# First moments and y taken from unnormalised sums in PSUM, with new orders around them, in an audio tower layer on 8 cores

**Trace summary.** The page is one execution under the profiler, slowest core; times in us unless marked ns, Lnnn a source line. Parts: engine busy times, 40 slices in busy tenths (PEclk is TensorE's granted clock), DMA queues, the critical chain, the costliest instruction groups (busy, mean ns, idle before and its releaser), DMA issues.

```text
span 48.1 us, 1091 instructions; the slowest of 8 cores (46.9 to 48.1 us)
## 1 busy us (share of the span) xinstructions
PE 40.1 (83%) x267; PEld 30.5 (63%) x267; DVE 36.0 (75%) x144; ACT 23.9 (50%) x69; POOL 12.8 (27%) x37
## 2 busy tenths in 40 slices
PE   0499999799489946999999999999999999888300
PEld 0233454278227727789997999999986999547100
DVE  0878006576799999999999998797998899961700
ACT  1900000302999993826869419899617222366200
POOL 1681000000029952144000055000000786830000
PEclk9999999999999999999999999999999999999996
DMA  0197699996000000000000000000000000000093
GB/s 0 37 227 63 176 292 297 211 254 132 26 7 7 0 14 0 0 0 0 7 0 0 0 0 0 0 0 0 14 0 0 7 0 0 7 0 0 0 365 125
DMA packets 2298, 2.73 MB, mean 57 GB/s; under 512 B 226, under 2 KB 1778, under 8 KB 2292
## 3 DMA queue, kind: packets, MB, share of 16 engines
q1 hardware_dynamic: 2260, 2.64, 21.6%
q0 software_dynamic: 32, 0.02, 1.0%
HBM read 2.07 MB, written 0.59 MB: 55 GB/s over the span
## 4 chain that ended last, share of the span: by engine, by line
PE 73%; issue 9%; DVE 7%; ACT 3%; DVEq 0%; ACTq 0%
PE psum L1021 11%; PE psum L1008 10%; PE psum L983 8%; PE psum L988 8%; PE psum L954 5%; PE psum L997 4%; PE psum L979 4%; PE psum L970 4%; PE psum L1013 3%; PE psum L1000 3%; PE psum L1003 3%; PE psum L1017 2%; DVE result L696 2%; PE psum L992 2%; PE psum L958 2%
## 5 line engine op out<-in xcount | busy, mean ns | idle before, releaser
L1021 PE MATMUL psum<-warm 128*128 128x512 bf16 x21 | 7.2, 483 | 1.8 <-DVE warm L583 1.8
L343 POOL TENSOR_TENSOR rstd<-var,minus_half 128x1 f32<-128x1 f32 x6 | 3.4, 577 | 13.9 <-DVE var L624 13.9
L1008 PE MATMUL psum<-mix,q_ch 97*128 97x224 f32 (+1 forms) x24 | 5.2, 356 | 0.1
L1021 PEld LDWEIGHTS psum<-warm 128*128 128x128 bf16 x21 | 2.2, 114 | 4.4 <-issue 3.5
L350 POOL TENSOR_TENSOR rstd<-var,minus_half 128x2 f32<-128x2 f32 (+1 forms) x4 | 2.5, 638 | 8.0 <-DVE var L675 8.0
L1008 PEld LDWEIGHTS psum<-mix,q_ch 97*128 97x128 f32 (+1 forms) x24 | 4.3, 190 | 0.4 <-issue 0.4
L983 PE MATMUL psum<-w_hi,yt 128*128 128x416 f32 x12 | 4.0, 372 | 0.0
L436 ACT ACTIVATE seg_p<-seg_p 128x192 f32<-128x192 f32 x2 | 0.7, 355 | 6.1 <-DVE seg_p L609 6.1
L988 PE MATMUL psum<-yt,w_hi 128*96 128x384 f32 x12 | 3.6, 352 | 0.1
L983 PE MATMUL psum<-w_lo,yt 128*128 128x416 f32 x9 | 3.2, 351 | 0.0
L979 PE MATMUL psum<-w_hi,yt 128*128 128x416 f32 x6 | 2.3, 378 | 1.0 <-DVE yt L630 1.0
(11 more groups left out here) (121 smaller groups left out, 107.9 us busy)
## 6 DMA issues: line engine op xcount, KB each, us to landing
x_tok<-x_tok_dram SPq DMA_DIRECT2D x2, 288.0 KB, 7.7
w_raw<-w_first_dram SPq DMA_DIRECT2D x1, 304.0 KB, 8.8
x_ch<-x_ch_dram SPq DMA_DIRECT2D x1, 288.0 KB, 7.5
out<-result SPq DMA_DIRECT2D x1, 288.0 KB, 2.5
x_ch<-x_ch_dram SPq DMA_DIRECT2D x1, 192.0 KB, 2.6
out<-result SPq DMA_DIRECT2D x1, 192.0 KB, 2.2
wp_ext<-wp_t_dram SPq DMA_DIRECT2D x1, 168.0 KB, 6.7
rest_raw<-w_second_dram SPq DMA_DIRECT2D x1, 152.0 KB, 8.6
```

What stands on the lines that cost most here:

```text
L343: nc.gpsimd.tensor_tensor(rstd1[b][:, t:t + 1], var1[b][:, t:t + 1], minus_half[:, t:t + 1], ALU.pow).then_inc(rstd1_done, 1)
L1008: last = nc.tensor.matmul(out_ps(b, t), q_ch[b][0:k, g, t * P:(t + 1) * P], mix[b][0:k, g, :], start=(g == 0), stop=(g == 1))
L1021: nc.tensor.matmul(bank(free_bank)[:, 0:4 * P].rearrange("p (r c) -> p r c", c=P), still, still.unsqueeze(1).to_broadcast([P, 4, P]), star ...
```

**Old kernel.**

| | before |
|---|---|
| time, median of 3 runs (lowest to highest) | 49.69 us (49.55 to 49.9) |
| the profiled execution | 49.66 us |
| its span, slowest core | 48.1 us (all cores: 46.9 to 48.1) |
| PE busy | 40.1 us, 83% |
| DVE busy | 36.0 us, 75% |
| ACT busy | 23.9 us, 50% |
| POOL busy | 12.8 us, 27% |
| PE share of the chain that ended last | 73% |
| fillers (L1021) | 21, 7.2 us busy, 10.7% of that chain |

**Reference program.**

```python
xs = x.reshape(B, -1, SEGMENT_SIZE, D)[:, :, ::DILATION_RATE, :]
scores = jnp.einsum('bnqd,bnkd->bnqk', xs, xs) * scale
attn = jax.nn.softmax(scores, axis=-1)
h = jnp.einsum('bnqk,bnkd->bnqd', attn, xs).reshape(B, -1, D)

kv = jnp.einsum('bhnd,bhne->bhde', k, v) / math.sqrt(D)
out = jnp.einsum('bhnd,bhde->bhne', q, kv)
h = h + (out.transpose(0, 2, 1, 3).reshape(B, N, C) @ Wp.T + bp)

all_logits = jnp.einsum('bsd,nd->bsn', _layernorm(h), weights_in)
act = jax.nn.gelu(logits, approximate=False)
h = h + jnp.einsum('bsn,nd->bsd', coeff, weights_out)
```

**Modification.** The statistics are taken from the undivided sums in PSUM, and y from them too. Dividing by z scales mean and deviation alike, so y stays the same if the variance gets EPS·z² in place of EPS: `sum_squares` makes it. h is made by ScalarE alone, behind y. std1, which later scales the router's part, is now var · rstd / z. Of the fillers 6, 4, 6, 1 and 4 in a row, 3, 0, 4, 0 and 4 stay. Rounding and repeating of the second weights lie on ScalarE alone, and GpSimd's mask is cut later, its left-over halves of the weights in the other order. The output goes out in four transfers instead of three. All copies of the values and of the keys by token lie on ScalarE, as does the second batch's mix; VectorE takes over two of four `queries_by_channel` and one copy of coefficients, GpSimd `normalise_queries(1, 0)` and the first batch's `first_steps` and `later_steps`. PSUM banks are dealt out anew. The diff's core:

```diff
             sp.dma_start(w_out[:, :], w_out_leaf).then_inc(w_out_loaded, 16)
+            sp.wait_ge(result_done_vector, 2)
+            sp.dma_start(out[:, 0, 0:NT - 1, :], result[0][:, 0:NT - 1, :]).then_inc(stored, 16)
             sp.wait_ge(result_done, 1)
-            sp.wait_ge(result_done_vector, 2)
-            sp.dma_start(out[:, 0, :, :], result[0][:, :, :]).then_inc(stored, 16)
+            sp.dma_start(out[:, 0, NT - 1, :], result[0][:, NT - 1, :]).then_inc(stored, 16)
             sp.wait_ge(result_done, 2)
             sp.wait_ge(result_done_vector, 3)
             sp.dma_start(out[:, 1, 0:NT - 1, :], result[1][:, 0:NT - 1, :]).then_inc(stored, 16)
             sp.wait_ge(result_done_vector, 4)
             sp.dma_start(out[:, 1, NT - 1, :], result[1][:, NT - 1, :]).then_inc(stored, 16)
-            sp.wait_ge(stored, 16 * 3)
+            sp.wait_ge(stored, 16 * 4)
...
+            nc.gpsimd.dma_start(w_in[:, :], w_in_leaf).then_inc(w_in_loaded, 16)
+            clear_identity()
             fill_mask()
-            pool.wait_ge(mask_filled, 1)
-            cut_mask_below()
-            clear_identity()
-            pool.wait_ge(mask_cut, 1)
-            cut_mask_above()
+            build_ones()
             pool.wait_ge(ident_cleared, 1)
             build_identity()
-            build_ones()
             pool.wait_ge(var1_done, 1)
             first_deviations(0, 0)
             pool.wait_ge(var1_done, 2)
             first_deviations(0, 1)
             pool.wait_ge(var1_done, 3)
             first_deviations(0, 2)
-            pool.wait_ge(rest_high_done, 1)
-            low_second_weights(K_COLUMNS)
+            cut_mask_below()
+            pool.wait_ge(mask_cut, 1)
+            cut_mask_above()
             pool.wait_ge(rest_high_done, 2)
             low_second_weights(QV_COLUMNS)
             pool.wait_ge(var1_done, 4)
             first_deviations(1, 0)
             pool.wait_ge(var1_done, 5)
             first_deviations(1, 1)
+            low_second_weights(K_COLUMNS)
             pool.wait_ge(var1_done, 6)
             first_deviations(1, 2)
...
+            act.wait_ge(s_shifted, 2)
+            exponentials(1)
             act.wait_ge(w_a_loaded, 16)
             round_first_weights(QV_COLUMNS)
-            act.wait_ge(s_shifted, 2)
-            exponentials(1)
-            act.wait_ge(seg_rz_done, 2)
+            act.wait_ge(w_b_loaded, 16)
+            round_second_weights(K_COLUMNS)
+            act.wait_ge(rest_loaded, 16)
+            round_rest(K_COLUMNS)
+            act.wait_ge(seg_pt_done, 2)
+            blocks(1)
+            round_rest(QV_COLUMNS)
+            act.wait_ge(y_done, 1)
+            tokens(0, 0)
+            act.wait_ge(yt_done, 1)
+            round_first(0, 0)
+            round_second(0, 0)
+            act.wait_ge(y_done, 2)
             tokens(0, 1)
+            act.wait_ge(yt_done, 2)
+            round_first(0, 1)
+            round_second(0, 1)
+            round_second_weights(QV_COLUMNS)
+            act.wait_ge(wp_router_done, 1)
+            act.wait_ge(wp_t_loaded, 16)
+            copy_projected_router()
+            repeat_second_weights(QV_COLUMNS)
+            act.wait_ge(yt_done, 3)
+            round_first(0, 2)
+            round_second(0, 2)
             act.wait_ge(seg_rz_done, 3)
             tokens(0, 2)
             round_first_weights(K_COLUMNS)
-            act.wait_ge(seg_pt_done, 2)
-            blocks(1)
-            act.wait_ge(w_b_loaded, 16)
-            act.wait_ge(rest_loaded, 16)
-            round_rest(K_COLUMNS)
-            repeat_second_weights(QV_COLUMNS)
-            round_rest(QV_COLUMNS)
-            act.wait_ge(seg_rz_done, 4)
+            act.wait_ge(y_done, 4)
             tokens(1, 0)
-            act.wait_ge(yt_done, 1)
-            round_second(0, 0)
-            round_first(0, 0)
-            act.wait_ge(seg_rz_done, 5)
-            tokens(1, 1)
-            act.wait_ge(yt_done, 2)
-            round_second(0, 1)
-            round_first(0, 1)
-            act.wait_ge(yt_done, 3)
-            round_first(0, 2)
-            round_second(0, 2)
             repeat_second_weights(K_COLUMNS)
-            act.wait_ge(wp_t_loaded, 16)
-            copy_projected_router()
-            act.wait_ge(seg_rz_done, 6)
-            tokens(1, 2)
-            round_second_weights(K_COLUMNS)
-            act.wait_ge(wp_ready, 1)
+            act.wait_ge(yt_done, 4)
+            round_first(1, 0)
             mix_bias(0)
-            mix_bias(1)
-            act.wait_ge(yt_done, 4)
             round_second(1, 0)
-            round_first(1, 0)
             act.wait_ge(q_shifted, 1)
...
-            def tokens(b, t):
-                nc.vector.tensor_scalar(h[b][:, t, :], h_ps(b, t)[:, 0:D], seg_rz[b][:, t:t + 1], None, ALU.mult).then_inc(h_copied_vector, 1)
             def first_statistics(b, t):
-                nc.vector.bn_stats(stats1[b][:, t, :], h[b][:, t, :]).then_inc(stats1_done, 1)
+                nc.vector.bn_stats(stats1[b][:, t, :], h_ps(b, t)[:, 0:D]).then_inc(stats1_done, 1)
             def first_moments(b, t):
                 nc.vector.bn_aggr(moments1[b][:, t, :], stats1[b][:, t, :]).then_inc(moments1_done, 1)
+            def sum_squares(b, t):
+                nc.vector.tensor_scalar(seg_zz[b][:, t:t + 1], h_ps(b, t)[:, D:D + 1], h_ps(b, t)[:, D:D + 1], EPS, ALU.mult, ALU.mult)
             def first_variances(b, t):
-                nc.vector.tensor_scalar(var1[b][:, t:t + 1], moments1[b][:, t, 1:2], EPS, None, ALU.add).then_inc(var1_done, 1)
+                nc.vector.tensor_scalar(var1[b][:, t:t + 1], moments1[b][:, t, 1:2], seg_zz[b][:, t:t + 1], None, ALU.add).then_inc(var1_done, 1)
             def normalise(b, t):
-                nc.vector.tensor_scalar(y[b][:, t, 0:D], h[b][:, t, :], moments1[b][:, t, 0:1], rstd1[b][:, t:t + 1],
+                nc.vector.tensor_scalar(y[b][:, t, 0:D], h_ps(b, t)[:, 0:D], moments1[b][:, t, 0:1], rstd1[b][:, t:t + 1],
                                         ALU.subtract, ALU.mult).then_inc(y_done, 1)
...
-            def mix_heads(b):
-                nc.vector.tensor_copy(mix[b][0:CH, :, :], mix_ps(b)).then_inc(mix_ready_vector, 1)
+            def scaled_variances(b):
+                nc.vector.tensor_tensor(std1[b][:, :], var1[b][:, :], seg_rz[b][:, :], ALU.mult)
             def first_spreads(b):
-                nc.vector.reciprocal(std1[b][:, :], rstd1[b][:, :])
+                nc.vector.tensor_tensor(std1[b][:, :], std1[b][:, :], rstd1[b][:, :], ALU.mult)
             def add_router(b, t):
...
             clear_warm()
-            fill_ones(1)
             mark_rows()
             query_ones(1)
+            clear_blocks(0)
+            clear_blocks(1)
+            fill_ones(1)
             clear_rest()
-            query_ones(0)
-            clear_blocks(1)
-            clear_blocks(0)
+            fill_ones(0)
             dve.wait_ge(s_done, 3)
             score_maxima(0)
             dve.wait_ge(s_max_done, 1)
...
             dve.wait_ge(s_max_done, 2)
             shift_scores(1)
             dve.wait_ge(h_done, 1)
+            first_statistics(0, 0)
+            sum_squares(0, 0)
             segment_sums(0, 0)
-            dve.wait_ge(h_done, 2)
-            segment_sums(0, 1)
-            dve.wait_ge(seg_rz_done, 1)
-            tokens(0, 0)
-            dve.wait_ge(h_done, 3)
-            segment_sums(0, 2)
-            dve.wait_ge(h_copied_vector, 1)
-            first_statistics(0, 0)
-            dve.wait_ge(h_copied, 1)
-            first_statistics(0, 1)
             dve.wait_ge(stats1_done, 1)
             first_moments(0, 0)
-            dve.wait_ge(h_copied, 2)
-            first_statistics(0, 2)
+            dve.wait_ge(h_done, 2)
+            first_statistics(0, 1)
             dve.wait_ge(moments1_done, 1)
             first_variances(0, 0)
+            sum_squares(0, 1)
+            dve.wait_ge(stats1_done, 2)
             first_moments(0, 1)
+            dve.wait_ge(h_done, 3)
+            first_statistics(0, 2)
+            dve.wait_ge(moments1_done, 2)
+            first_variances(0, 1)
+            segment_sums(0, 1)
+            sum_squares(0, 2)
             dve.wait_ge(stats1_done, 3)
             first_moments(0, 2)
-            dve.wait_ge(moments1_done, 2)
-            first_variances(0, 1)
-            low_first_weights(QV_COLUMNS)
+            dve.wait_ge(rstd1_done, 1)
+            normalise(0, 0)
             dve.wait_ge(moments1_done, 3)
             first_variances(0, 2)
-            dve.wait_ge(rstd1_done, 1)
-            normalise(0, 0)
-            dve.wait_ge(w_high_a_done, 2)
-            low_first_weights(K_COLUMNS)
-            dve.wait_ge(h_done, 4)
-            segment_sums(1, 0)
+            dve.wait_ge(w_high_a_done, 1)
+            low_first_weights(QV_COLUMNS)
             dve.wait_ge(rstd1_done, 2)
             normalise(0, 1)
-            dve.wait_ge(h_done, 5)
-            segment_sums(1, 1)
```

(182 more changed lines are left out.)

224 lines of the change are left out of this document (97 added, 127 removed).

**After the run.** Run time went up by 1.2%.

The changed kernel took 50.19 us in the median of 4 runs (50.11 to 50.29), beside 49.73 us (49.55 to 49.9, 4 runs) for the kernel before: a ratio of 1.0116, 95% interval 1.0071 to 1.0161. It is slower by 1.2%. In some executions one die runs at a lower granted clock and takes longer: ratios leave those out (tail_order's rests on the two that remain), medians in us do not, so the two can differ by some tenths of a per cent, and the profiled executions of tail_order and both_restored are among them and are read for the leaf stage alone.

What follows compares the result with a forecast made beforehand. TensorE, hardly ever idle from 24 us on, was taken to set the end, so the start of the query and value passes counted. Of 0.9 us gained there about 0.7 would last: 49.7 - 0.7 = 49.0 us, range 48.1 to 49.9.

Steps and rivals of the forecast that it cites:

- The statistics straight from PSUM: First tile, from scaling to y: without that scaling (0.42 us) and the wait for h, y comes 0.8 to 1.2 us earlier.
- The first segment products: At the start: fewer fillers help little, as the second batch's channels land at 9.5 us; shift -0.1 to +0.3 us.
- The passes begin earlier: Query and value passes: six done instead of one when repeated weights arrive near 18.6 us, second half waiting; 0.9 us gained.
- The rest of the program keeps about 0.7 us: Behind the passes: stages keep their length with TensorE hardly ever idle, so about 0.7 of 0.9 us gained lasts.
- The tail's chain: At the end: VectorE and ScalarE steps hardly get shorter, so about 0.7 of the 0.9 us gained is kept.
- The strongest rival: Before 9.5 us: half the fillers gone, TensorE slows, 1 to 1.5 us lost, 50.0 us; no chance of its own given.

Runs made afterwards that it cites:

- tail_order: The changed kernel with TensorE's order in the leaf stage put back to that of the kernel before: 50.4 us, ratio 1.0161 to the kernel before.
- both_restored: The changed kernel with TensorE's leaf-stage order of the kernel before and its 21 fillers: 49.6 us, ratio 1.0016 to the kernel before.

**Why the prediction was wrong.**

49.0 us was forecast, with a range of 48.1 to 49.9, and 50.19 us measured.

**The main cause of the measured time is the new leaf stage.** From the first leaf product to the end of the last it takes 3.63 to 4.38 us where it took 2.71, 1.24 us more in the mean of eight cores. With the 21 fillers put back and nothing else, the kernel took 49.71 us, ratio 1.0031 to the kernel before. With the old leaf stage put back too, on TensorE, ScalarE and VectorE, with the two output transfers that wait for it, and all else of the change left as it is, the stage took 2.77 to 2.86 us and the kernel 48.62 us, ratio 0.9753, 2.5% under the kernel before. So the leaf stage is worth 2.8 points of the ratio and the fillers 0.85, about 0.4 us. Beside it the stretch between the first pass and the first leaf product loses 1.10 us; that stretch is as long in the kernel of 48.62 us, and what in the change makes it so no run has shown.

- *The statistics straight from PSUM bring y 0.8 to 1.2 us earlier.* Right where TensorE is at its full pace. From the first segment product to the first transposed y 4.02 us pass before on seven of eight cores and 3.16 us after on three, 0.86 us less; on the other five it is 3.68 to 4.44 us, and with all fillers 3.15 or 3.16 us on all eight.
- *The first segment products move by -0.1 to +0.3 us, as the second batch's channels land only at 9.5 us.* They came 0.28 us earlier in the mean. The 9.5 us rested on the slowest core, where that transfer took 7.5 us; it took 4.2 to 5.3 us on the other seven.
- *The passes begin earlier, six are done by 18.6 us, and the second half then waits for the repeated weights.* The direction is right and the size nearly so: on the slowest core the first begins at 17.58 us and six are done at 18.98; in the mean of the cores the passes begin 1.07 us earlier. The wait did not come: the seventh pass starts 0.19 us behind the sixth on every core, as two passes without a wait do.
- *The rest of the program keeps about 0.7 us, as the stages behind keep their length.* This step failed, and twice: in the middle, and in the tail. From the first pass to the first leaf product the changed kernel takes 24.67 to 24.91 us, the kernel before 23.59 to 23.86, so the whole lead is spent before the leaf stage. About half is lost from the passes to the first transposed keys (16.70 to 23.74 against 17.77 to 24.25, 7.04 against 6.48 us in the means), with the same 36 instructions on TensorE. On core 0 VectorE and ScalarE are busy in 6.82 and 6.10 of those 7.04 us (6.30 and 3.94 of 6.57 before), and TensorE stops for halves of the transposed y that VectorE has only just made, 0.34 us at the third tile alone. That TensorE was full in this stretch before meant that its inputs came in time; begun earlier and in a new order, it reached some of them too early. The fillers alone in the kernel before leave the stretch at 23.75 to 23.86 us, and with the old leaf stage and all fillers it is still 24.66 to 24.80, so neither is its cause. Which of the moved pieces of work on VectorE and ScalarE is stays open.
- *The tail's chain is hardly shorter.* That took its length for given. It grew by 0.92 us on the cores at full clock, because its order was changed on three engines at once: TensorE puts a residual and two transposes between leaf products, ScalarE finishes a tile ahead of the last coefficients, and VectorE copies coefficients and a tile before it makes the last ones. The lower clock on five cores makes it 1.24 us in the mean.
- *The strongest rival, TensorE falling back to its slow pace before 9.5 us, 1 to 1.5 us lost (50.0 us).* The slow pace came on five of eight cores, where the six segment products take 2.30 us instead of 1.22. It got a share of the loss, not the most: with all fillers they take 1.22 us on every core, and at 49.71 us the kernel is still not faster than before. The kernel before with the fewer fillers alone took 50.08 us, ratio 1.0108 (1.0008 to 1.0207). That its 50.0 us lies near the measured 50.19 is luck.

Why is the new stage long? In the changed kernel's chain TensorE is the limit from 42.02 to 45.89 us on core 2: three leaves by themselves take 0.52 us each and the last three 1.08, 2.64 us in all. Core 3 of the kernel before:

```profile
41.35 0.59 PE L1017 MATMUL psum<-w_out,coef_t 32*128 32x192 f32 x4 [0.29 <-ACT coef_t L467]
41.87 0.54 PE L1011 MATMUL psum<-ident,coef 128*32 128x128 f32 x2
42.62 0.27 PE L1011 MATMUL psum<-ident,coef 128*32 128x128 f32 x1 [0.20 <-DVE coef L694]
42.81 1.24 PE L1017 MATMUL psum<-w_out,coef_t 32*128 32x192 f32 x8
```

Here the first two leaves take 0.52 us together, until the transpose at 41.87, and the last four 1.24, 1.76 us in all. What stands between the leaves takes 0.97 us now and 0.94 before. So nearly the whole 0.92 us lies in leaves that stand alone: one costs as much as two adjacent ones.

The weight loads on core 3 of the changed kernel, in order of time:

```profile
40.71 0.30 PEld L1012 LDWEIGHTS psum<-h,ident 128*128 128x128 f32 x2 [0.23 <-issue]
41.23 0.29 PEld L1016 LDWEIGHTS psum<-w_out,coef_t 32*128 32x128 f32 x2 [0.23 <-issue]
41.75 0.11 PEld L1010 LDWEIGHTS psum<-ident,coef 128*64 128x64 f32 x1 [0.23 <-issue]
...
43.26 0.29 PEld L1016 LDWEIGHTS psum<-w_out,coef_t 32*128 32x128 f32 x2 [0.25 <-issue]
```

and on core 3 of the kernel before:

```profile
42.81 0.94 PEld L1017 LDWEIGHTS psum<-w_out,coef_t 32*128 32x128 f32 x8
```

At four places between a leaf product on 32 rows and a product on 128 rows, the first three shown and one at 42.50, the weight loader waits 0.23 us; inside the row of eight of the kernel before it does not. The kernel before has one such place. The wait at 43.26, ahead of the last leaf, is another: ScalarE copies that leaf's coefficients behind a finished tile, until 43.15. The Trainium skill, page TensorEngine Tiling (Array Packing), section Key Properties, says that "Changing tiling mode (not just tile) drains the TensorE"; the trace agrees, with 0.23 us at each of the four places.

But TensorE's order put back alone did not shorten the stage (3.77 us), as then ScalarE's order held the last leaf; with ScalarE's copy moved too, and all fillers, it took 3.14 us on most cores (49.19 us in all), and with VectorE's work as before 2.77. That TensorE's order alone does not mend the stage, and that ScalarE's and VectorE's each then shorten it, is shown; the kernel with TensorE's new order and the old order on the other two was not run, so the share of each in the 0.92 us rests on the traces alone.

On four cores the granted clock fell to 0.50 (1.2 GHz) at 43.4 to 43.9 us, within the lengthened stage, and made it 0.5 to 0.75 us longer still (4.12 to 4.38 against 3.63 us). The shorter stage of 2.77 us ended before such a fall on six of eight cores.

**What to carry to other kernels.**

That an engine is busy in 99% of a stretch shows that its inputs came in time, not that a lead won ahead of the stretch will last through it; look at how far ahead each input is ready before counting the lead to the end. A tail in which three engines hand small tiles to one another is a chain by its order: price a new order there engine by engine, the copy that the last product needs above all. Keep small products of one shape together on TensorE, and take fillers away only after reading the pace of the products behind them on every core, not on the slowest alone.

**What the runs showed of the hardware.**

- TensorE's pace halves with the granted clock still shown as 1.00 in the windows: six segment products in 1.22 us on some cores and 2.30 us on others of the same execution. The instructions ahead of them are the same on every core; the landings of the transfers differ. The Trainium skill, page TensorE: Matmul & The Clock Gate, Part 1, says that the array runs at half its clock until it has been kept busy, and that the same kernel can come up at different moments; the durations agree, with three cores at 1.22 us and five at 2.30, though the windows show 1.00 for both.
- Two adjacent leaves, on different groups of 32 rows, take 0.59 us together, and one alone takes 0.56 (core 3 of the changed kernel, at 40.22).
- The granted clock fell to 0.50 at 43.4 to 43.9 us on four of eight cores of the changed kernel (0, 1, 4 and 6), after TensorE had been busy for 0.73 to 0.96 us of each of the two us from 40 to 42 and for all of the us from 42 to 43; on the other four it fell at 45.2 us or later.
- Splitting off the last tile of the first batch into a transfer of its own went with a shorter end: from the last leaf product to the end of the span 3.35 us before, 2.60 after, 2.97 in the kernel with the old leaf stage and four transfers (means over the cores). Part of it is only that results come further apart in the longer stage.
